# A new order of the 30 node windows, bounded scatters behind the 16th gather, and a reordered first stage in a graph-attention kernel

**Profile.** The page is one execution under the profiler, slowest core; times in us unless marked ns, Lnnn a source line. Parts: engine busy times, 40 slices in busy tenths (PEclk is TensorE's granted clock), DMA queues, the critical chain, the costliest instruction groups (busy, mean ns, idle before and its releaser), DMA issues.

```text
span 1907.9 us, 29427 instructions
## 1 busy us (share of the span) xinstructions
PE 1308.0 (69%) x6897; PEld 1045.9 (55%) x6897; DVE 1296.7 (68%) x2572; ACT 787.3 (41%) x2841; POOL 1455.6 (76%) x2199
## 2 busy tenths in 40 slices
PE   4999960018487578585868676766758585857687
PEld 1444430017476467575757565666657474756575
DVE  4634012558787878686869696968787786868781
ACT  3544420205444444443535353544444454544441
POOL 0164568868888888888888888888888888888800
PEclk9999985558778788788888888887979797888788
DMA  6366768323333333333333333333333333333400
GB/s 158 111 198 173 197 184 269 96 75 98 91 89 98 84 96 97 97 95 98 95 97 97 96 96 98 96 93 98 96 95 97 98 95 96 97 95 97 94 5 4
DMA packets 86562, 202.20 MB, mean 106 GB/s; under 512 B 32445, under 2 KB 44663, under 8 KB 82341
## 3 DMA queue, kind: packets, MB, share of 16 engines
q0 software_dynamic: 57552, 147.97, 28.9%
q10 hardware_dynamic: 9596, 33.95, 5.9%
q1 hardware_dynamic: 19201, 18.44, 3.6%
HBM read 160.14 MB, written 40.07 MB: 105 GB/s over the span
## 4 chain that ended last, share of the span: by engine, by line
POOL 55%; issue 15%; PE 5%; DVE 5%; POOLq 3%; ACT 1%; DMA 1%; DVEq 0%; SPq 0%; ACTq 0%
POOL rows L900 37%; POOL space_ring L932 13%; PE y_ps L1512 2%; PE hid_ps L1498 2%; POOL space_edge L932 2%; POOL out_dram L908 1%; DVE fold_ps L1078 1%; POOL xrows L900 1%; ACT rows L1401 1%; DVE rows L1074 1%; POOLq L956 1%; POOLq L971 1%; POOLq L913 1%; POOLq L803 1%; DMA xrows<-table,idx_x 0%
## 5 line engine op out<-in xcount | busy, mean ns | idle before, releaser
L900 POOL DMA_INDIRECT rows<-table,idx_st x982 | 944.8, 962 | 176.2 <-issue 173.9
L1512 PE MATMUL y_ps<-w,hT 128*128 128x256 f32 (+1 forms) x1920 | 519.5, 428 | 319.7 <-ACT hT L1391 319.7
L1512 PEld LDWEIGHTS y_ps<-w,hT 128*128 128x128 f32 (+1 forms) x1920 | 393.1, 212 | 409.9 <-ACT hT L1391 344.6
L1498 PE MATMUL hid_ps<-zT,w 128*128 128x128 f32 (+1 forms) x3840 | 491.7, 291 | 0.0
L1498 PEld LDWEIGHTS hid_ps<-zT,w 128*128 128x128 f32 x3840 | 480.6, 206 | 13.7 <-issue 10.8
L1401 ACT ACTIVATE rows<-rows,ex 128x65 f32<-128x65 f32 x1320 | 326.0, 345 | 110.9 <-DVE ex L1065 110.9
L1391 ACT ACTIVATE hT<-hid_ps,b1t 128x128 f32<-128x128 f32 (+1 forms) x960 | 269.5, 363 | 212.3 <-PE hid_ps L1498 212.3
L1078 DVE TENSOR_TENSOR fold_ps<-rows,fold_ps 128x780 f32<-128x780 f32 (+1 forms) x348 | 326.4, 938 | 28.4 <-DVE rows L1074 5.0
L932 POOL MEMSET space_ring<- 128x280 uint8 x838 | 292.0, 348 | 0.4
L579 PE MATMUL feat_ps<-wc,xnT 128*125 128x512 f32 x480 | 219.5, 601 | 0.5 <-ACT xnT L517 0.5
L1074 DVE TENSOR_TENSOR rows<-rows,fold_ps 128x2340 f32<-128x2340 f32 (+1 forms) x76 | 189.7, 2528 | 3.9 <-DVE rows L1074 3.9
(11 more groups left out here) (198 smaller groups left out, 1189.1 us busy)
## 6 DMA issues: line engine op xcount, KB each, us to landing
table<-stage ACTq DMA_DIRECT2D x30, 924.0 KB
rows<-table,idx_st POOLq DMA_INDIRECT x982, 2.8
w<-in_L_ffn_W_dram SPq DMA_DIRECT2D x16, 512.0 KB, 14.1
node_row<-ranked SPq DMA_DIRECT2D x30, 132.0 KB, 2.4
table<-stage ACTq DMA_DIRECT2D x30, 107.2 KB
x_all<-in_x_dram SPq DMA_DIRECT2D x2, 1120.0 KB
wc<-_L_gnn_conv_weights_dram ACTq DMA_DIRECT2D x2, 1024.0 KB, 9.4
x_all<-in_x_dram SPq DMA_DIRECT2D x2, 560.0 KB
```

The source lines that it names most:

```text
L900: q.indirect_dma_start(buf[:, k, :], None, table, bass.IndirectOffsetOnAxis(idx[:, col + k:col + k + 1], 0)).then_inc(landed, 16)
L1498: last = t.matmul(hid_ps[e % 2][:, m * P:m * P + n], w1[:, e, k, m * P:(m + 1) * P], zT[:, k, 0:n], start=(k == 0), stop=(k == KD - 1))
L1512: last = t.matmul(y_ps[p % 2][0:n, (e % 2) * D:(e % 2 + 1) * D], hT[e % 2][:, k, 0:n], w2[:, e, k, :], start=(k == 0), stop=(k == KH - 1))
```

**Old kernel.**

| | before |
|---|---|
| median of 3 runs | 1915.44 us (1913.58 to 1917.29) |
| the profiled execution | 1909.56 us, span 1907.9 us |
| busy: GpSimd (POOL) | 1455.6 us, 76% |
| busy: TensorE (PE) | 1308.0 us, 69% |
| busy: VectorE (DVE) | 1296.7 us, 68% |
| busy: ScalarE (ACT) | 787.3 us, 41% |
| mean granted TensorE clock | 0.832 |
| row gathers of the second stage (L900, `rows`) | 982, of 962 ns |

**Reference program.**

```python
x = x + gnn(layernorm(x), ...)          # N = 3750, D = 256, R = 8, H = 4, HD = 64
    feat_all = einsum('ni,rhid->rnhd', inputs, conv_weights)
    el = sum(feat_all[type, src] * attn_l[type], -1)
    er = sum(feat_all[type, dst] * attn_r[type], -1)
    e = leaky_relu(el + er); ex = exp(e - segment_max(e, dst)); alpha = ex / segment_sum(ex, dst)
    h = segment_sum(alpha * feat_all[type, src], dst) + h_bias
x = x + ffn(layernorm(x), ...)          # 8 experts, top 2: gelu(x @ W1 + b1) @ W2 + b2
```

**Change tried.** Windows: the blocks are now taken as 0, 15, 1, 29, 2, 28, 3, 27, ..., 13, 17, 14, 16. The block of 38 nodes is the fourth window; its 90 empty rows carry node numbers from N upwards, and every scatter has a bounds check at N - 1. The last window has all 128 rows. The scatter of a finished window stands behind the 16th gather, not the 8th. First stage: the attention vectors reach all partitions by DMA and no longer through TensorE and ScalarE; the first group of normalized tiles is 3, ahead of the seeks; the table scores follow their own tile from the third tile on, not two tiles later; VectorE takes 18 seek columns and ScalarE 13, and the first 18 column gathers may start when VectorE's are done; VectorE's second half of the attention products (`wa`) comes behind them.

```diff
-    GROUPS = ((0, 5), (5, 10), (10, 20), (20, 30))
+    GROUPS = ((0, 3), (3, 10), (10, 20), (20, 30))
+    LANDED = (10, 18, 23, 27, 30, 31)
-    LAG = 2
+    TOGETHER = 3
-    AT_OFFS, AT_DEG, AT_NB = 13, 25, 27
+    AT_OFFS, AT_DEG, AT_NB = 12, 23, 24
-    JD0, JD = 6, 16
+    JD0, JD = 6, 18
...
+        def landing_of(j):
+            return next(g for g, hi in enumerate(LANDED) if j < hi)
+
+        def scores_behind(i):
+            return range(TOGETHER) if i == TOGETHER - 1 else range(i, i + 1) if i >= TOGETHER else range(0)
...
+            load_x(0)
             for a, b in parts:
                 sp.dma_start(dst_sb[a:b, :], dst_v[a:b, :]).then_inc(dst_in, 16)
-            for i, a in enumerate((attn_l, attn_r)):
-                sp.dma_start(attn_row[0:1, i * FEAT:(i + 1) * FEAT], a.rearrange("r h d -> (r h d)").unsqueeze(0)
-                             ).then_inc(attn_in, 16)
-            load_x(0)
+            sp.dma_start(attnb[:, 0, :], attn_l.rearrange("r h d -> (r h d)").partition_broadcast(P)).then_inc(attn_in[0], 16)
             load_x(1)
+            sp.dma_start(attnb[:, 1, :], attn_r.rearrange("r h d -> (r h d)").partition_broadcast(P)).then_inc(attn_in[1], 16)
...
-            pool.wait_ge(chunk_ok, 1)
             for j in range(J1):
+                if j in (0, JD):
+                    pool.wait_ge(chunk_ok, 1 if j == 0 else 2)
                 g.indirect_dma_start(dchunk[:, j, :], None, dst.rearrange("(c e) -> c e", e=SEARCH),
                                      bass.IndirectOffsetOnAxis(chunk_u[:, j:j + 1], 0)
-                                     ).then_inc(chunk_in[min(j // 10, 2)], 16)
+                                     ).then_inc(chunk_in[landing_of(j)], 16)
...
+            norms(0)
+            dve.wait_ge(dst_in, NP)
+            go(v.tensor_copy(firsts[:], ...))
...
             dve.wait_ge(first_ok, 2)
             seeks(0, JD0)
-            norms(0)
-            dve.wait_ge(bcast_free, 2 * FB)
+            norms(1)
             dve.wait_ge(conv_in, 16 * KD)
-            for lr in range(2):
...
+            attention(0)
             dve.sem_inc(wa_ok, 1)
-            norms(1)
             seeks(JD0, JD)
-            dve.wait_ge(sought, J1 - JD)
...
+            v.tensor_copy(chunk_u[:, 0:JD], cnt[:, 0:JD]).then_inc(chunk_ok, 1)
...
+            attention(1)
             norms(2)
+            dve.wait_ge(sought, J1 - JD)
...
+            v.tensor_copy(chunk_u[:, JD:J1], cnt[:, JD:J1]).then_inc(chunk_ok, 1)
...
-            go(v.tensor_scalar(tmpT[:], rank_f[:], -2.0, 2.0 * W - 3.0, ALU.mult, ALU.add))
+            go(v.tensor_scalar(tmpT[:], rank_f[:], -2.0, 2.0 * W + 1.0, ALU.mult, ALU.add))
             go(v.scalar_tensor_tensor(out=rank_f[:], in0=rank_f[:], scalar=2.0, in1=tmpT[:], op0=ALU.mult, op1=ALU.min))
-            go(v.tensor_scalar(tmpT[:], rank_f[:], 0.0, float(W), ALU.is_lt, ALU.mult))
+            go(v.tensor_scalar(tmpT[:], rank_f[:], float(W), 1.0 - W, ALU.is_ge, ALU.mult))
...
-        def scatter(v, par, n=P):
+        def scatter(v, par):
...
-            q.indirect_dma_start(out, bass.IndirectOffsetOnAxis(oid[par][0:n, :], 0), xo[par][0:n, :],
-                                 None).then_inc(out_done[par], 16)
+            q.indirect_dma_start(out, bass.IndirectOffsetOnAxis(oid[par][:], 0), xo[par][:], None,
+                                 bounds_check=N - 1, oob_is_err=False).then_inc(out_done[par], 16)
...
-                if k == SLOTS and (not isinstance(w, int) or w >= 3):
+                if k == 2 * SLOTS and (not isinstance(w, int) or w >= 3):
                     scatter(w - 3, 1 - par)
...
-        scatter(W - 1, 1, LAST)
+        scatter(W - 1, 1)
...
-        experts(u, LAST)
+        experts(u)
```

More of the change, by code:

```diff
@@ L210, in phase1 @@
         dchunk = t("dchunk", [TN, J1, SEARCH], I32)
-        attn_row = dchunk[0:1].rearrange("p j e -> p (j e)")[:, 0:2 * FEAT].bitcast(F32)
         spacer = dchunk[:].rearrange("p j e -> p (j e)")[:, 0:W * 70].bitcast(U8).rearrange("p (w e) -> p w e", w=W)
@@ L245, in phase1 @@
         x_in = [sem(f"x_in{g}") for g in range(len(GROUPS))]
-        dst_in, et_in, conv_in, attn_in, hb_in = (sem(n) for n in ("dst_in", "et_in", "conv_in", "attn_in", "hb_in"))
+        dst_in, et_in, conv_in = (sem(n) for n in ("dst_in", "et_in", "conv_in"))
+        attn_in = [sem(f"attn_in{i}") for i in range(2)]
         ident0, ident_ok, pool_const, pool_mask = (sem(n) for n in ("ident0", "ident_ok", "pool_const", "pool_mask"))
         ones_ok, cols_ok = sem("ones_ok"), sem("cols_ok")
-        bcast_ok, bcast_free = sem("bcast_ok"), sem("bcast_free")
+        bcast_ok = sem("bcast_ok")
         first_x_ok, first_ok = sem("first_x_ok"), sem("first_ok")
@@ L253, in phase1 @@
         wa_ok = sem("wa_ok")
-        chunk_ok, chunk_in = sem("chunk_ok"), [sem(f"chunk_in{g}") for g in range(3)]
+        chunk_ok, chunk_in = sem("chunk_ok"), [sem(f"chunk_in{g}") for g in range(len(LANDED))]
         bins_ok, offs_ok, rank_ok = sem("bins_ok"), sem("offs_ok"), sem("rank_ok")
@@ L299, in _ @@
             load_x(3)
-            sp.wait_ge(pool_const, 2)
-            sp.dma_start(ranked_v[LAST:P, W - 1, :], zeros[:]).then_inc(zero_out, 16)
+            sp.wait_ge(pool_const, 4)
+            sp.dma_start(ranked_v[LAST:P, 3, :], zeros[:]).then_inc(zero_out, 16)
             sp.wait_ge(erow_ok, 1)
@@ L326, in _ @@
             g.memset(zero_u[:], 0).then_inc(pool_const, 1)
-            g.memset(zeros[:], 0).then_inc(pool_const, 1)
+            g.memset(zeros[:, 0:D], 0).then_inc(pool_const, 1)
+            g.memset(zeros[:, D + 1:XW], 0).then_inc(pool_const, 1)
+            g.iota(zeros[:].bitcast(I32)[:, D:D + 1], pattern=[[1, 1]], base=N, channel_multiplier=1).then_inc(pool_const, 1)
             g.iota(node_i[:], pattern=[[1, J1]], base=0, channel_multiplier=J).then_inc(pool_const, 1)
@@ L366, in _ @@
             v.memset(ones[:], 1.0).then_inc(ones_ok, 1)
-            dve.wait_ge(pool_const, 5)
+            dve.wait_ge(pool_const, 7)
             st.did(v.tensor_copy(bin_f[:], bin_i[:]))
@@ L371, in _ @@
             v.tensor_scalar(node_h[:], node_f[:], -0.5, None, ALU.add).then_inc(node_ok, 1)
[L372 to L376, removed]
             def norms(g):
@@ L397, in seeks, with attention @@
                                        accum_out=cnt[:, j:j + 1]))
-            dve.wait_ge(first_ok, 2)
-            seeks(0, JD0)
-            norms(0)
-            dve.wait_ge(bcast_free, 2 * FB)
-            dve.wait_ge(conv_in, 16 * KD)
-            for lr in range(2):
+            def attention(lr):
+                dve.wait_ge(attn_in[lr], 16)
                 for k in range(KD):
@@ L409, in _ @@
                                        scratch[:].rearrange("p (a d) -> p a d", d=HD), AX_X, ALU.add))
+            norms(0)
+            dve.wait_ge(dst_in, NP)
+            go(v.tensor_copy(firsts[:], dst_sb[:].rearrange("p (c e) -> p c e", e=SEARCH)[:, :, 0]))
+            dve.wait_ge(ident_ok, 1)
+            v.tensor_tensor(first_x[:], bc(firsts[:], 1, TN), bc(ident[0:TN, 0:TN], 2, CF), ALU.mult
+                            ).then_inc(first_x_ok, 1)
+            dve.wait_ge(first_ok, 2)
+            seeks(0, JD0)
+            norms(1)
+            dve.wait_ge(conv_in, 16 * KD)
+            attention(0)
             dve.sem_inc(wa_ok, 1)
-            norms(1)
             seeks(JD0, JD)
-            dve.wait_ge(sought, J1 - JD)
-            go(v.tensor_scalar(cnt[:, JD:J1], signs[:], 0.5, NF / 2, ALU.mult, ALU.add))
-            go(v.tensor_scalar(cnt[:], cnt[:], -1.0, 0.0, ALU.add, ALU.max))
-            v.tensor_copy(chunk_u[:], cnt[:]).then_inc(chunk_ok, 1)
+            go(v.tensor_scalar(cnt[:, 0:JD], cnt[:, 0:JD], -1.0, 0.0, ALU.add, ALU.max))
+            v.tensor_copy(chunk_u[:, 0:JD], cnt[:, 0:JD]).then_inc(chunk_ok, 1)
             dve.wait_ge(et_in, 2 * NP)
@@ L421, in _ @@
                                    op1=ALU.add).then_inc(erow_ok, 1)
+            attention(1)
             norms(2)
+            dve.wait_ge(sought, J1 - JD)
+            go(v.tensor_scalar(cnt[:, JD:J1], signs[:], 0.5, NF / 2, ALU.mult, ALU.add))
+            go(v.tensor_scalar(cnt[:, JD:J1], cnt[:, JD:J1], -1.0, 0.0, ALU.add, ALU.max))
+            v.tensor_copy(chunk_u[:, JD:J1], cnt[:, JD:J1]).then_inc(chunk_ok, 1)
             for j in range(J1):
-                if j % 10 == 0 and j < 30:
-                    dve.wait_ge(chunk_in[j // 10], 160 if j < 20 else 16 * (J1 - 20))
+                if j == 0 or j in LANDED:
+                    g = landing_of(j)
+                    dve.wait_ge(chunk_in[g], 16 * (LANDED[g] - j))
                 st.did(v.tensor_scalar(seek[:, 0:SEARCH], dchunk[:, j, :], node_f[:, j:j + 1], 0.0, ALU.is_lt,
@@ L489, in _ @@
                 act.dma_start(wc[:, k, :], conv[:, k, :]).then_inc(conv_in, 16)
[L491 to L498, removed]
             def seeks(lo, hi):
@@ L520, in features @@
             def features(i):
```

(33 more changed lines are left out.)

**Outcome.** The edit saved 2.9% of the run time.

| | before | after |
|---|---|---|
| median | 1916.37 us (4 runs, 1913.58 to 1920.46) | 1861.23 us (4 runs, 1859.75 to 1861.74) |
| ratio after / before | | 0.9709, 95% interval 0.969 to 0.9728 |
| profiled execution, its span | 1909.56, 1907.9 us | 1861.03, 1859.3 us |
| first row gather of the second stage | 283.3 us | 259.0 us |
| end of the first window's gathers to that of the last's | 1470.1 us | 1463.2 us |

The change saves 55.1 us; the two profiled spans differ by 48.6 us. The busy times hardly move and the 982 row gathers still take 963 ns each, so what was saved is waiting.

A forecast was written before the change was run, and what follows sets the result against it. GpSimd's stream of gathers was taken to set the time from the first row gather on. The sum was 1915.4 - 20 (first stage) - 8 (loop) - 13 (end) = 1874 us, likeliest 1877 us, range 1864 to 1893.

The forecast's parts named there:

- the three places of the saving: First stage 20 us, loop 8 us and end 13 us, taken off 1915.4 us.
- First stage: Before the first row gather: products start near 21 us, VectorE's columns ready near 52 us; second stage starts 20 us earlier.
- TensorE is busy without a gap as before: First stage: once products start near 21 us instead of 41.4, TensorE runs on without idling.
- 3 us were held back: First stage: sum 1874 us, likeliest 1877 us, as 2 MB of broadcast DMA may take some of the gain.
- Loop: GpSimd's gather stream: eight more gathers ahead of each scatter cover its two waits, 8 us less.
- End: Closing windows: a middle block gathered last completes the last but one 16 us earlier against the same total; net 13 us less.
- The 3 us charged: End: the last window's rows come about when they are needed, which costs some 3 us.
- full experts in the last window add little: End: expert work over the full last window was expected to add only little time.
- The way to a slower kernel: Loop: short fourth and sixth windows make GpSimd wait in every light window, over 45 us lost, 1925 us; slower: 0.03.

**Why the prediction was right in its parts and too small in its sum.**

Forecast were 1877 us (1864 to 1893), 38 us less than the 1915.4 us it started from; measured were 1861.2 us, 55.1 us less than the 1916.4 us of before. The direction and the three places of the saving were right; two terms of the sum, the first stage and the end, were too small. The largest part of what was saved is the first stage. Changed alone, the first stage saved 29.4 us, the order of the windows (with the full last window that comes with it) 15.2 us and the later scatter 8.0 us, 52.6 us together; the 4.9 us of longer scatter waits that the new order brings by itself vanish when the scatter stands later.

**First stage: the step that failed, taken as 20 us, measured as 24 in the traces and 29 in the runs.** The prediction priced it by the start of the products, from 41.4 to about 21 us (measured 18.4), and by the index chain (VectorE's columns ready at 51.6 us, forecast near 52). It then said that from there TensorE is busy without a gap as before, and left out how the stage ends. Two things were missed. The scores and stores of the table used to lag two tiles, so three tiles' stores stood behind the last product, and 15.0 us passed from the last tile's products to the first row gather; with each tile stored at once it is 8.2 us. Putting only the last three tiles' stores back together moved the first gather from 259.0 to 266.0 us and cost 3.9 us.

The second thing missed is that the old first stage does not always end when it did in the trace that the sum was read from. Of four traces with the old first stage two began the second stage at 283 us and two at 290 us; with the new one unchanged it began at 259.0, 259.4 and 259.9 us. The old stage had four stage buffers and issued each store two tiles late, and in all four old traces ScalarE waited for stores to free a buffer, 4.1 to 10.0 us in all (6.3 us in the kernel before), with the new one never, although some of its stores too took 2 to 5 us to issue and not 0.77. In the two late traces a wait reached TensorE, which idled 3.2 and 4.6 us; the last products ended 5 to 6 us later than in the other two, and the first gather followed them up to 2 us later. The profiled execution of before was one of those at 283 us, and with 1909.56 us it was faster than every timed run of that kernel (median 1916.37 us), so a sum from its rows alone came out small. How often the late end occurs, and that the two-tile lag causes the waits, is not shown: a kernel after with only that lag was not run, nor were the other parts of the new first stage run one by one.

The prediction also had TensorE busy without a gap, and it was not: while the first three tiles' stores were issued in a row, it needed 6.1 us more for two tiles than for two later ones, 3.0 us of it idle. The 2 MB of attention vectors that are now broadcast by DMA, for which 3 us were held back, delayed nothing that shows: the products started earlier than forecast.

**Loop: right.** GpSimd's two waits of 4.3 us at the scatter were to go once eight more gathers stood ahead of it. They went; the gather stream is 6.9 us shorter, and moving the scatter alone saved 8.0 us.

**End: the mechanism was right, its size, 13 us, was not: from the last gathers to the end 17.8 us less in the spans.** The forecast was that a middle block gathered last completes the last but one window's rows 16 us earlier against the same total, less 3 us. A middle block gathered last takes 48.3 us against 32.0, and the last but one is complete 16.3 us earlier against the same total. The 3 us charged because the last rows would come when they are needed were not paid: VectorE idled 0.2 us ahead of them, as before, and from one window's weights to the next 45.5 us passed (45.8 before). The row that the prediction read as the first use of the last rows before, at 1833.5 us, is a later step; VectorE took them up at 1829.5 us, which changes nothing in the sum. And "full experts in the last window add little" was wrong in sign. With the last window's expert work widened from 38 to 128 nodes and nothing else changed, the kernel before fell from 1916.9 to 1912.5 us. Narrowed to 38 nodes, the kernel after took 1864.6 against 1861.2 us, in ranges that overlap, and 81.1 against 78.6 us from the last gathers to the end: by the traces 15.3 of the 17.8 us came with the order, and 2.5 us with the full window. TensorE needs the same time for 32 instructions of hidden products of either width at full clock (3.76 and 3.73 us), and with the narrow window the granted clock between the last two scatters was 0.86 to 0.95, against 1.00, and the stretch took 32.6 to 35.9 us against 30.2 to 30.4.

**The way to a slower kernel** was that short windows early in the loop would make GpSimd wait. With the new order alone it did wait longer, 13.4 us in all against 8.5, so 4.9 us and not 45; with the scatter behind the 16th gather it did not.

The cause of the 55 us is thus three separate removals of waiting around an unchanged stream of 982 row gathers. The stream starts 24 to 31 us earlier (29.4 us in the runs), it no longer waits for another engine (8.0 us), and it ends with a full middle window, whose gathers overlap the closing work and whose last stretch has a granted clock of 1.00 (15.2 us).

**What to carry to other kernels.**

Where one engine's stream sets the time, look at both of its ends: what it waits for before its first instruction, down to the last store that drains, and what is left behind its last; put last the piece whose transfers just cover the work that is still open, not the smallest, and time a narrow last piece against a full one. Before rows are added up, compare the profiled execution's time with the median: if it is faster, a wait that other executions have may be missing from its trace.

**What the runs showed of the hardware.**

- Less work on TensorE was slower. From the last but one scatter to the last, 186 or 187 instructions with 38-column hidden products took 32.6, 35.9, 35.9 and 35.7 us in four kernels, at granted clocks of 0.95, 0.86, 0.86 and 0.86; with 128 columns, 187 or 188 instructions took 30.2, 30.2, 30.2 and 30.4 us at 1.00 in four others. TensorE's records show it busy for 93 to 94% of the stretch in all of them, so that share doesn't tell the two apart. In one narrow kernel the clock fell from 1.00 to a mean of 0.68 over 16 instructions of second products with 128x38 weights (5.24 us against 3.65 us elsewhere in the stretch), with no idle time before them. Whether these or the 38-column hidden products draw the lower clock was not tried apart. The Trainium skill (TensorE: Matmul & The Clock Gate, Part 1: The HAM clock gate) says that the clock has two states, 1.2 and 2.4 GHz, set by how busy the array has been recently; a mean of 0.86 is a mix of the two levels. That the clock stays at the upper one under steady work, the trace of the full window agrees with (1.00 throughout); with the narrow window it fell though the records show TensorE busy for 94% of the stretch.
- Float32 products with 128x128 weights took the same time for 38 and for 128 columns: 32 instructions in 3.76 and 3.73 us, at a granted clock of 1.00.
- Stores issued by ScalarE hold its queue, and for how long varies. The two transfers of one tile (1031 KB) took 0.77 us to issue for most tiles, which stand 7.5 us apart. When three tiles' stores followed one another they took 1.0, 3.3 and 4.5 us, and in the middle of the stage, at 7.5 us apart, 2.1 to 3.1 us for five tiles in a row. What slows the latter was not tried.
